# A transformer decoder layer chain on one core: side work of layer 3 placed only behind the weighted sums

### What does this kernel compute?

```python
x = _layernorm(x + _L0_attn_ref(x, ...))            # layer 1: causal attention, one head of 256
x = _layernorm(x + _L0_xattn_ref(x, ctx_768, ...))  # layer 2: cross attention, 8 heads of 128
x = _layernorm(x + _L0_ffn_ref(x, ...))             # layer 3: below

# layer 3 (B=4, S=1024, E=256, H=16 heads of D=16)
xh = x.reshape(B, S, H, D)
q_in = _apply_rope(xh, sin, cos).reshape(B, S, E); k_in = q_in; v_in = x
q, k, v = (each a projection 256 -> 256 with bias, split in 16 heads)
scores = jnp.einsum('bqhd,bkhd->bhqk', q, k) * scale
scores = jnp.where(causal[None, None], scores, -inf)
attn = jax.nn.softmax(scores, axis=-1)
ctx = jnp.einsum('bhqk,bkhd->bqhd', attn, v).reshape(B, S, E)
x1 = _layer_norm(x + ctx @ out_proj_w.T + out_proj_b, ln1_w, ln1_b)
# then 8 experts of 256 x 256, the best 2 of them for each token, and a second layer norm
```

### What was edited?

The side work was one merged list, taken at both places of a quad. Now it is two lists. The row-maximum products alone ("row") are taken at both places; all else ("full": transpositions, projections, outputs, layer norms) is taken only behind the weighted sum, ahead of the row-maximum products due there. The places are computed from the same shares as before, so an item that fell between the halves of the scores moves to the end of the same quad. No instruction is added or removed.

```diff
-    def merged(fill, extra, begin):
-        out = spread(fill, sum(cost for _, cost in fill)) if fill else []
-        if extra:
-            out += [(begin + (1 - begin) * z, name) for z, name in spread(extra, sum(cost for _, cost in extra))]
-        return sorted(out, key=lambda z: z[0])
+    def placed(side, begin):
+        return [(begin + (1 - begin) * z, name) for z, name in spread(side, sum(cost for _, cost in side))] if side else []
 
@@
-        side = merged(fills(G + 1) if G + 1 < PHASES else [], extra, 0.22 if g == 0 else 0.0)
+        row = placed(fills(G + 1) if G + 1 < PHASES else [], 0.0)
+        full = placed(extra, 0.22 if g == 0 else 0.0)
         weight = [4 * min(CHUNK, (c + 1) * CHUNK - j * P) / 1.2 + 400 for _, c, j in mine]
-        spent, put = 0.0, 0
+        spent, fill_put, put = 0.0, 0, 0
         for i, (_, c, j) in enumerate(mine):
             u = after + i
             if u + 1 < len(quads):
                 order.append(("s", *quads[u + 1], 0))
             spent += weight[i] * 0.5
-            put = take_until(side, put, spent / sum(weight))
+            fill_put = take_until(row, fill_put, spent / sum(weight))
             if u + 1 < len(quads):
                 order.append(("s", *quads[u + 1], 1))
             order.append(("pv", *quads[u]))
@@
             spent += weight[i] * 0.5
-            put = take_until(side, put, spent / sum(weight))
+            put = take_until(full, put, spent / sum(weight))
+            fill_put = take_until(row, fill_put, spent / sum(weight))
     return order + [("rt", PHASES - 1, 1)] + [name for name, _ in output(B - 1)]
```

### What does the profiler show before the change?

The page is one execution under the profiler, slowest core; times in us unless marked ns, Lnnn a source line. Parts: engine busy times, 40 slices in busy tenths (PEclk is TensorE's granted clock), DMA queues, the critical chain, the costliest instruction groups (busy, mean ns, idle before and its releaser), DMA issues. The chain is left out here.

```text
span 2526.4 us, 35627 instructions
## 1 busy us (share of the span) xinstructions
PE 2156.5 (85%) x12532; PEld 1567.3 (62%) x12532; DVE 1518.7 (60%) x3313; ACT 1124.6 (45%) x1996; POOL 326.5 (13%) x418
## 2 busy tenths in 40 slices
PE   7777768998899799899955889889898999478988
PEld 6666655887788688788843344444444443267777
DVE  1666646765676476567623556656665666357777
ACT  0333325855786486578611345445544535310000
POOL 0000000000000100000033020040032020213343
PEclk9888889999999999999976699889988979878888
DMA  4011130000000000000023113121321211121110
GB/s 129 34 50 50 50 94 25 1 9 9 18 1 9 26 1 9 10 18 1 9 70 50 26 26 50 27 59 26 51 59 26 36 26 34 54 70 50 50 41 25
DMA packets 73045, 89.25 MB, mean 35 GB/s; under 512 B 15096, under 2 KB 63808, under 8 KB 72640
## 3 DMA queue, kind: packets, MB, share of 16 engines
q1 hardware_dynamic: 71760, 86.52, 13.7%
q10 hardware_dynamic: 1136, 0.73, 0.1%
HBM read 45.01 MB, written 16.78 MB: 24 GB/s over the span
## 5 line engine op out<-in xcount | busy, mean ns | idle before, releaser
L1615 DVE TENSOR_REDUCE soft_mx<-soft_bank 128x1 f32<-128x512 f32 (+3 forms) x640 | 377.2, 631 | 177.4 <-PE soft_bank L1389 136.5
L1525 ACT ACTIVATE soft_pT<-soft_psS 128x1024 f32<-128x1024 f32 (+3 forms) x384 | 307.2, 812 | 238.3 <-PE soft_psS L1416 184.2
L928 DVE TENSOR_TENSOR attn_pT<-attn_ring,attn_pT 128x512 fp32r<-128x512 f32 (+1 forms) x320 | 218.2, 683 | 82.5 <-ACT attn_pT L866 82.1
L905 DVE TENSOR_REDUCE attn_nmax<-attn_psS 128x1 f32<-128x616 f32 x256 | 203.0, 795 | 96.1 <-PE attn_psS L83 95.7
L866 ACT ACTIVATE attn_pT<-attn_ring 128x512 fp32r<-128x512 f32 (+1 forms) x320 | 193.6, 605 | 140.0 <-PE attn_ring L814 119.3
L1381 PE MATMUL soft_bank<-keep_ks,soft_qs 48*128 48x512 f32 (+3 forms) x768 | 168.5, 458 | 70.9 <-DVE soft_mx L1615 53.5
L847 ACT ACTIVATE attn_prob<-attn_psS,attn_nmax 128x616 f32<-128x616 f32 x256 | 199.9, 782 | 27.1 <-DVE attn_nmax L905 16.6
L856 ACT ACTIVATE attn_prob<-attn_prob,attn_rinv 128x616 f32<-128x616 f32 x256 | 202.8, 828 | 0.0
L1381 PEld LDWEIGHTS soft_bank<-keep_ks,soft_qs 48*128 48x128 f32 x768 | 77.4, 202 | 193.4 <-DVE soft_mx L1615 120.3
L814 PE MATMUL attn_ring<-keep_ident,attn_prob 128*128 128x128 f32 (+1 forms) x1280 | 189.9, 273 | 3.9 <-DVE attn_pT L928 2.5
L1429 PE MATMUL soft_psO<-soft_pT,keep_V 128*32 128x512 f32 (+3 forms) x1536 | 183.3, 553 | 0.0
(11 more groups left out here) (278 smaller groups left out, 4470.5 us busy)
## 6 DMA issues: line engine op xcount, KB each, us to landing
soft_qs<-soft_qk SPq DMA_DIRECT2D x192, 64.0 KB, 2.4
keep_ks<-soft_qk SPq DMA_DIRECT2D x192, 64.0 KB, 2.4
keep_xs<-x_layer SPq DMA_DIRECT2D x9, 1024.0 KB, 5.4
keep_xT<-in_xT SPq DMA_DIRECT2D x5, 1024.0 KB, 7.3
keep_xs<-in_x SPq DMA_DIRECT2D x5, 1024.0 KB, 5.8
keep_x1s<-x_attended SPq DMA_DIRECT2D x5, 1024.0 KB, 5.5
keep_xns<-x_layer SPq DMA_DIRECT2D x5, 1024.0 KB, 7.9
fold_x_all<-in_x SPq DMA_DIRECT2D x4, 1024.0 KB, 13.5
```

What stands on the lines that cost most here:

```text
L905: nc.vector.tensor_reduce(nmax[:, n:n + 1], psS[n % 2][:, :, 0:JH], XY, ALU.max, negate=True).then_inc(max_done, 1)
L928: nc.vector.tensor_tensor(pT[1][0:rows, g % PT_RING, :], ring[at["p", u, j] % RING][0:rows, :], pT[0][0:rows, g % PT_RING, :].bitcast(F32) ...
L1525: nc.scalar.activation(pT[:, (2 * u + z) % 4, :, 0:wd], psS[z][:, :, 0:wd], ACT.Exp, scale=SCALE3).then_inc(exp_done, 1)
L1615: nc.vector.tensor_reduce(heads, bank[at[name] % RING3][:, 0:len(zs) * wd].rearrange("p (z w) -> p z w", w=wd), X, ALU.max).then_inc(dve_r ...
```

### How fast was the old version?

| | before |
|---|---|
| time, median of 3 runs | 2517.45 us (2512.34 to 2520.09) |
| the profiled execution: its time | 2528.17 us |
| the profiled execution: its span | 2526.4 us |
| TensorE busy | 2156.5 us (85%) |
| VectorE busy | 1518.7 us (60%) |
| ScalarE busy | 1124.6 us (45%) |
| GpSimd busy | 326.5 us (13%) |

### Did it help?

Run time went up by 3.0%.

The changed kernel takes 2591.38 us (median of 4 runs, 2582.85 to 2604.41) against 2517.55 us, a ratio of 1.030 (95% interval 1.0254 to 1.0347): 74 us slower. The forecast was 2528 us with 2541 us as the upper end.

A forecast was written before the change was run, and what follows sets the result against it. TensorE was taken to bound the stretch, waiting mostly for VectorE to read row-maximum products out of the three-bank ring. 2517.45 + 6 + 4 + 1 = 2528 us, slower, with 2512 to 2541 us as the range.

The forecast's parts named there:

- what does not bind: TensorE waits for exponentials only 2.3 us in all, so taking evictions out from between two exponentials frees nothing.
- the rope buffer: First term: at GpSimd's one rope buffer, transpositions of two chunks become neighbours; wait grows 2.06 us, three times: 6 us.
- x and the value projection: Second term: x's second transposition moves next to the value projection, exposing its low part's 1.4 us, three times: 4 us.
- the third term: Row-maximum products between scores lose cover for VectorE's reads, those behind long bunches wait less: net 1 us, give or take 6.
- the argument for the other side: VectorE catches up on maxima during the bunch; 109 waits shrink by a third, 18 us, giving 2509 us; chance of faster 0.15.

The follow-up runs named there:

- changed, with half of each maximum: Against the changed kernel, order untouched, VectorE takes each row maximum over only the first half of the columns; 2547.15 us, ratio 1.0116 to the kernel before.

### Why was the prediction wrong: two terms right, the third missed by a factor of some 40, and the clock left out?

**The main cause.** The changed list puts transpositions, projections and outputs ahead of the row-maximum products behind the weighted sum. So between such a product and the next one, between the scores, there is only one half of scores, and VectorE must first serve the side item. TensorE's waits for row maxima went from 53.5 to 90.4 us. They are most of the 42 us by which all its waits grew; the rest of the 74 us is a lower granted clock. With only the order of these two kinds of work turned round, every item staying in the new place, the waits for maxima fell to 47.0 us and the time from 2591 to 2500 us, below the 2516 us of the kernel before.

**Right: what does not bind.** The forecast said that no exponential holds TensorE up, so that clearing the space between two of them frees nothing. TensorE's wait for them was 2.5 us before and 2.0 us after.

**Right: the rope buffer.** It said that the last transposition of one rope chunk and the first of the next become neighbours, and that the wait for GpSimd's single buffer grows by 2.06 us three times, 6 us. It grew from 5.89 to 7.93 us at the spot and from 25.6 to 31.7 us in all.

**Right: x and the value projection.** Another 1.4 us three times, 4 us, was forecast for the low part of x. The wait went from 3.7 to 7.8 us. On top came 3.4 us in which row-maximum products wait for the same eviction, which the forecast did not have. With both neighbourhoods taken apart and the row maxima first, the kernel took 2480 us against 2500 us with the row maxima first alone. Of these 20 us, 16 are these two waits; the granted clock was also slightly higher (0.912 against 0.909).

**Wrong: the third term, the row-maximum products.** It was put at 1 us, give or take 6, as if losing cover between the scores and gaining time behind long bunches cancelled. It measured 36.9 us. The diff had the answer in two lines that the forecast did not price: the full list is taken before the row list. Counting the list shows it: pairs of row-maximum products with only one half of scores between them go from 77 to 119, and in 51 of them instead of 6 the first stands directly behind a side item. The waits in those pairs went from 5.4 to 49.3 us, about 1 us for each pair; all other waits for maxima together fell by 7 us, from 48.1 to 41.1. So the loss and the gain that were thought to cancel were 44 and 7 us. At one q/k projection that did not move at all, the row-maximum product behind it now waits 1.66 us where it waited for nothing, because the 1.5 us of projection stand in front of the pair and not within it. A long item within the pair is free cover; in front of it, it is a delay. With the old places kept and only this order imposed, the kernel is 21 us slower (2537 against 2516 us).

**Also wrong: the argument for the other side.** It was that VectorE catches up on maxima during a long bunch, which would shrink the waits by 18 us. That holds for the maxima in front of the bunch: with the row maxima first these waits fell, though only by 6.5 us, from 53.5 to 47.0. With the work moved and its old mixed order kept, they rose to 67.7 us and the kernel took 2580 us, since most moved items then land ahead of the product. Neither the place nor the order decides alone. The old places with the row maxima first were not run, so whether the new place has any share in the 2500 us is open.

**Missing: the clock.** The forecast had no term for it. TensorE's share of the loss can be read from the stretch from 1340 us to the end of the last weighted sum, in which TensorE does the same work in every kernel. The columns are us, busy of PE, PEld, DVE, ACT and POOL, granted clock of TensorE (1.00 is 2.4 GHz, 0.50 is 1.2 GHz), DMA share, GB/s; in order the kernel before, the changed one, and the one with the new places and the old mixed order:

```profile
1340.00:2170.30 830.30, 729.24 (x4842) 346.69 (x4840) 480.36 (x907) 386.18 (x539) 112.79 (x124) 0.88 0.21 38
...
1340.00:2227.50 887.50, 742.75 (x4842) 351.35 (x4841) 481.04 (x907) 390.15 (x539) 114.26 (x124) 0.86 0.20 36
...
1340.00:2228.80 888.80, 766.58 (x4836) 366.55 (x4835) 481.10 (x906) 387.80 (x538) 110.60 (x121) 0.83 0.20 35
```

| kernel (profiled execution) | stretch, us | TensorE busy | TensorE's waits | granted clock |
|---|---|---|---|---|
| before | 830.3 | 729.2 | 99.4 | 0.88 |
| changed | 887.5 | 742.8 | 143.0 | 0.86 |
| new places, row maxima first | 815.1 | 712.6 | 99.8 | 0.89 |
| the same, two neighbourhoods taken apart | 795.0 | 707.5 | 84.6 | 0.91 |
| old places, side items first | 834.9 | 719.4 | 113.6 | 0.89 |
| new places, mixed order | 888.8 | 766.6 | 120.1 | 0.83 |
| changed, with half of each maximum | 869.6 | 756.3 | 111.8 | 0.83 |

The changed kernel's stretch is 57 us longer: 44 us of waits, and 14 us in which the same matmuls take longer at a lower clock. With the new places and the mixed order it is 58 us longer, and there the clock is the larger part: 21 us of waits and 37 us of slower matmuls. The kernel with the row maxima first is 15 us shorter than before with the same waits; all of its gain is faster matmuls.

For the medians the clock costs more than in this pair of executions. The granted clock, averaged over the execution, was 0.901 (median) in the runs before and 0.885 in those after. Within the changed kernel's own runs, 2604.41 us came with 0.879 and 2582.85 us with 0.890, so 0.001 of mean clock goes with 1.96 us; fitted within the runs of the other kernels it is 1.6 to 2.5 us. An estimate from the 1.96: 0.016 is 31 us, and 42 and 31 make about the 74 us.

How the clock falls can be seen at the rope wait, in the changed kernel's windows (same columns):

```profile
1700.00:1702.50 2.50, 2.37 (x18) 1.59 (x17) 0.57 (x1) 0.98 (x2) 0.00 (x0) 1.00 0.06 19
...
1707.50:1710.00 2.50, 0.00 (x0) 0.00 (x0) 0.00 (x0) 0.00 (x0) 2.50 (x3) 1.00 0.00 0
1710.00:1712.50 2.50, 0.00 (x0) 0.00 (x0) 0.00 (x0) 0.00 (x0) 2.42 (x2) 0.69 0.00 0
1712.50:1715.00 2.50, 1.17 (x6) 0.87 (x6) 0.00 (x0) 0.00 (x0) 2.42 (x3) 0.50 0.00 0
```

and in those of the kernel before:

```profile
1695.00:1697.50 2.50, 0.00 (x0) 0.00 (x0) 1.29 (x2) 0.00 (x0) 2.50 (x3) 1.00 0.00 0
1697.50:1700.00 2.50, 0.00 (x0) 0.00 (x0) 0.00 (x0) 0.00 (x0) 2.42 (x2) 0.52 0.00 0
1700.00:1702.50 2.50, 1.63 (x6) 1.00 (x6) 0.00 (x0) 0.44 (x1) 2.42 (x4) 0.50 0.03 7
```

In the changed kernel TensorE stands still from 1705.9 to 1713.8 us, the clock goes from 1.00 to 0.50, and the transpositions after the wait take 1.09 us instead of 0.66. The kernel before shows the same after its wait of 5.89 us, with the same 1.09 us, so this drop is not one that the change added. The Trainium skill, page "TensorE: Matmul & The Clock Gate", Part 1, says that throttled is the default state and that activity releases it. This trace agrees: the clock was 1.00 while TensorE worked and 0.50 once it had stood idle. The Trainium skill also gives, on the same page under "Terms", the penalty as the time at the low clock times one minus the ratio, so half of that time at half clock. Here 0.001 of mean clock at 2590 us is 5.2 us more at the low level (0.001 x 2590 / 0.5), and by the 1.96 us that costs about 0.38 of it; within the runs of the other kernels it is 0.3 to 0.5. These are estimates from few runs each, and by them the measured penalty is mostly below the half.

What is left open: which of the many short waits brings the clock down was not separated. The clock does not follow the sum of the waits alone. With the new places and the mixed order the stretch had 120.1 us of waits, with the old places and the side items first 113.6 us, nearly the same, and yet the clock of their executions was 0.879 to 0.885 in the first and 0.895 to 0.903 in the second.

### What carries over to other kernels?

Where two engines meet over a small ring of buffers, write down what stands between one producer's use of the ring and its next, and put the long items that need few buffers inside that gap, not in front of it. When a change splits one ordered list in two, the order in which the two are taken is a change of its own: turned round, it was worth 91 us here. Price a loss of cover from the count of pairs that lose it; here each pair with a side item in front cost about 1 us. Then add the clock: on a TensorE that is busy nearly nine tenths of the time, 42 us of new short waits came with slower matmuls, 31 us of them by the estimate above. And look at the clock before a gain is put down to waits: the 2500 us kernel waits as long as the one before it.

### What did the runs show that was not expected?

With all heavy side work behind the weighted sum and the row maxima first, the kernel takes 0.993 of the time before, and 0.985 with the rope and x neighbourhoods taken apart by one place each. And one and the same list gives times that spread with the clock: in ten executions of the 2500 us kernel the time went from 2491.06 us at a mean granted clock of 0.913 to 2509.17 us at 0.903, with the same order of instructions.
